# Four graph layers on eight cores: the last pair's projection unsplit, its residual on VectorE, more slots, new orders

### Which function is being tuned?

```python
def layer0_and_3(feats, adj, W, b, w_q, w_k):        # b_q, b_k left out
    fp = feats @ W + b
    logits = fp @ w_q + (fp @ w_k).T
    masked = logits + (1.0 - adj) * -1e9
    masked = where(masked >= 0, masked, 0.01 * masked)
    return softmax(masked) @ fp + feats

def layer1(x, adj, Wq, Wk, Wc, gamma, beta):
    scores = (x @ Wq + bq) @ (x @ Wk + bk).T / 16    # masked where adj == 0
    x = x + (softmax(scores) @ x) @ Wc
    return layernorm(x) * gamma + beta

def layer2(x, adj, Wq, Wk, Wv, w_g):                 # 8 heads of 32 features
    bias = x @ w_g[:D] + (x @ w_g[D:]).T + b_g + log(adj + 1e-9)
    attn = softmax(Q @ K.T / sqrt(32) + bias)        # one per head
    return concat(attn @ V) + x

x = layer3(layer2(layer1(layer0(x, adj), adj), adj), adj)
```

### What does the change do?

The residual of layer 2 for the two single graphs of the last pair (7 and 8) goes from GpSimd to VectorE, with its own semaphore. For these graphs ScalarE copies the whole transposed input as fp32 to a new buffer, `lo3` is left out, and `p3` multiplies fp32 by fp32 in two products instead of six fp32r ones. Layer 3's projections get two slots instead of one, `x3` three instead of two. All five lists and the table of banks are replaced.

```diff
-    "fp0": 2, "fp3": 1, "x1": 2, "x2": 3, "x3": 2, "y": 2,
+    "fp0": 2, "fp3": 2, "x1": 2, "x2": 3, "x3": 3, "y": 2,
...
 SYNC_ORDER = """
-table:0 w0:0 xt:1 xt:2 adj:0 adj:1 wk1:0 x:0 wq1:0 xt:3 xt:4 x:1 adj:2 w1c:0 w2k:0 adj:3 x:2 w2v:0 w2q:0 rows1:0
-rows2:0 x:3 w3:0 xt:5 x:4 xt:6 xt:7 adj:4 y:0 adj:5 adj:6 x:5 y:1 x:6 x:7 adj:7 y:2 y:3 y:4 y:5 y:6 y:7 y:8
+table:0 adj:0 w0:0 wk1:0 xt:1 wq1:0 adj:1 xt:2 w2q:0 x:0 xt:3 w1c:0 x:1 adj:2 adj:3 xt:4 w3:0 w2v:0 x:2 rows2:0 w2k:0
+rows1:0 xt:5 x:3 adj:4 x:4 xt:6 x:5 x:6 adj:5 adj:6 y:0 x:7 xt:7 adj:7 y:1 y:2 y:3 y:4 y:5 y:6 y:7 y:8
 """
 TENSOR_ORDER = """
-warm:0 sp0:0 cst:0 p0:0 p0b:0 sr0:0 kb0:0 p0:1 p0:2 kb0:1 pt0:0 cst1:0 pv0:0 comb:0 pt0:1 xt1:0 kb0:2 p0:3 pv0:1 tt1:0
...
-pt2_1:8 pt2_0:8 pt3:5 pv2:7 xt3:6 pt2_2:8 pt2_3:8 ot2:7 pv3:5 pv2:8 p3:6 ot2:8 kb3:6 xt3:7 xt3:8 p3:7 p3:8 kb3:7 pt3:6
-kb3:8 pv3:6 pt3:7 pt3:8 pv3:7 pv3:8
+warm:0 sp0:0 cst:0 p0:0 p0b:0 sr0:0 kb0:0 p0:1 cst1:0 kb0:1 pt0:0 comb:0 pv0:0 pt0:1 p0:2 xt1:0 pv0:1 p0:3 kb0:2 tt1:0
...
+pt2_1:8 pt3:4 pt2_3:8 pt2_0:8 pv2:7 xt3:6 pv3:4 ot2:7 pv2:8 p3:6 pt3:5 ot2:8 kb3:6 xt3:7 pv3:5 xt3:8 p3:7 p3:8 kb3:7
+pt3:6 kb3:8 pv3:6 pt3:7 pt3:8 pv3:7 pv3:8
...
+        xt3 = sb("xt3_sb", [P, C, G, P])
...
-                eng.wait_ge(drained[before[0]], before[1] + 1 + ends_apart)
+                left = s["hi3"] if before[0] == "xt3" and before[1] >= LAST else drained[before[0]]
+                eng.wait_ge(left, before[1] + 1 + ends_apart)
...
             def x_transposes(n, src, *src_done):
...
-                        ready(pe, done, pair)
+                        if n == 3 and pair >= LAST:
+                            ready(pe, s["last_x3"], pair - LAST)
+                        else:
+                            ready(pe, done, pair)
...
+                    elif n == 3 and pair >= LAST:
+                        ready(pe, s["hi3"], pair)
...
                     for part, g in enumerate(halves(n, pair)):
                         take_bank(pe, name, pair, part)
+                        if n == 3 and pair >= LAST:
+                            for c in range(C):
+                                last = pe.matmul(bank_of(name, pair, part)[:, 0:DX], xt3[:, c, g, :], wide[weight][:, c, :],
+                                                 start=(c == 0), stop=(c == C - 1))
+                            continue
                         last = split_products(bank_of(name, pair, part)[:, 0:DX],
...
-                    act.activation(at(xhi[n], pair)[:, :, span(n, pair)], src, ACT.Copy).then_inc(hi_done, 1)
+                    to = xt3 if n == 3 and pair >= LAST else at(xhi[n], pair)
+                    act.activation(to[:, :, span(n, pair)], src, ACT.Copy).then_inc(hi_done, 1)
...
-                        ready(dve, s["x3_ready"], pair)
+                        if pair >= LAST:
+                            ready(dve, s["last_x3"], pair - LAST)
+                        else:
+                            ready(dve, s["x3_ready"], pair)
...
+            def last_residual_sum2(pair):
+                ready(dve, drained["ot2"], pair)
+                ready(dve, s["x2_ready"], LAST)
+                if pair == LAST:
+                    read_out(dve, made["xt3"], pair, "x3")
+                    read_out(dve, drained["pv3"], pair, "x3")
+                gs = span(3, pair)
+                dve.tensor_tensor(at(x3, pair)[:, gs], at(o2, pair)[:, gs], at(x2, pair)[:, gs], ALU.add)\
+                   .then_inc(s["last_x3"], 1)
```

More of the change, by code:

```diff
@@ L76 @@
[L76 to L85, removed]
@@ L86 @@
-pt2_1:8 pt2_0:8 pt3:5 pv2:7 xt3:6 pt2_2:8 pt2_3:8 ot2:7 pv3:5 pv2:8 p3:6 ot2:8 kb3:6 xt3:7 xt3:8 p3:7 p3:8 kb3:7 pt3:6
-kb3:8 pv3:6 pt3:7 pt3:8 pv3:7 pv3:8
+warm:0 sp0:0 cst:0 p0:0 p0b:0 sr0:0 kb0:0 p0:1 cst1:0 kb0:1 pt0:0 comb:0 pv0:0 pt0:1 p0:2 xt1:0 pv0:1 p0:3 kb0:2 tt1:0
+xt1:1 xc1:0 kb0:3 s1:0 pt0:2 tt1:1 sp3:0 pt1:0 xc1:1 pv1:0 pt0:3 s1:1 pv0:2 p0:4 pt1:1 xt1:2 pv0:3 pv1:1 xc1:2 xt2:0
+tt1:2 xt1:3 qt2:0 kt2:0 v2:0 s1:2 cb2:0 sc:0 xt2:1 pt1:2 tt1:3 pv1:2 xc1:3 pt2_1:0 kt2:1 v2:1 qt2:1 s1:3 pt2_3:0 cb2:1
@@ new lines @@
+xt2:2 pt2_0:0 pt2_2:0 sc:1 pv2:0 pt1:3 kt2:2 ot2:0 pv1:3 v2:2 xt3:0 pt2_0:1 qt2:2 cb2:2 p3:0 pt2_3:1 kb3:0 kb0:4
+pt2_2:1 pt2_1:1 sc:2 xt2:3 pv2:1 p0:5 ot2:1 v2:3 pt0:4 kt2:3 pt3:0 xt3:1 pt2_3:2 pt2_2:2 pv0:4 p3:1 xt1:4 kb0:5 cb2:3
+pt2_1:2 kb3:1 qt2:3 tt1:4 pt2_0:2 sc:3 xc1:4 pv2:2 pt0:5 pv3:0 s1:4 ot2:2 pv0:5 p0:6 pt2_0:3 pt1:4 xt3:2 pt2_1:3 xt1:5
+pv1:4 pt2_3:3 p3:2 pt2_2:3 kb0:6 kb3:2 xc1:5 pv2:3 pt3:1 tt1:5 ot2:3 p0:7 s1:5 pt0:6 xt3:3 pv3:1 pt3:2 pv0:6 p3:3
+pt1:5 xt2:4 kb3:3 pv3:2 xt1:6 pv1:5 kt2:4 kb0:7 xc1:6 tt1:6 pt0:7 v2:4 pv0:7 qt2:4 s1:6 xt1:7 cb2:4 xt2:5 sc:4 pt1:6
@@ new lines @@
+tt1:7 xc1:7 pv1:6 s1:7 v2:5 pt3:3 pt2_2:4 kt2:5 pt2_3:4 cb2:5 pt2_0:4 pt1:7 qt2:5 pv1:7 pt2_1:4 xt2:6 sc:5 pv3:3 pv2:4
+v2:6 ot2:4 pt2_3:5 qt2:6 kt2:6 xt3:4 cb2:6 pt2_2:5 pt2_1:5 sc:6 xt2:7 pt2_0:5 p3:4 pv2:5 kt2:7 kb3:4 ot2:5 v2:7 qt2:7
+cb2:7 xt3:5 pt2_3:6 sc:7 pt2_1:6 pt2_0:6 pt2_2:6 p3:5 pt2_1:7 pv2:6 pt2_2:7 kb3:5 pt2_0:7 ot2:6 pt2_2:8 pt2_3:7
+pt2_1:8 pt3:4 pt2_3:8 pt2_0:8 pv2:7 xt3:6 pv3:4 ot2:7 pv2:8 p3:6 pt3:5 ot2:8 kb3:6 xt3:7 pv3:5 xt3:8 p3:7 p3:8 kb3:7
+pt3:6 kb3:8 pv3:6 pt3:7 pt3:8 pv3:7 pv3:8
@@ L88 @@
 """
 SCALAR_ORDER = """
[L91 to L104, removed]
+sr0c:0 w0hi:0 log:0 exp0:0 pt0c:0 hi0:2 exp0:1 whi0:0 mhi:0 hi0:3 pt0c:1 log:1 hi1:0 chi:0 tt1c:0 hi1:1 exp0:2 hi0:4
+xc1c:0 pt0c:2 exp1:0 pt1c:0 tt1c:1 exp0:3 xc1c:1 whi1:0 whi3:0 pt0c:3 whi2:0 exp1:1 pt1c:1 hi1:2 hi2:0 tt1c:2 hi0:5
@@ new lines @@
+xc1c:2 hi1:3 qt2c:0 kt2c:0 exp1:2 hi2:1 pt1c:2 exp2_1:0 tt1c:3 exp2_3:0 xc1c:3 exp2_2:0 exp2_0:0 pt2_1c:0 qt2c:1
+kt2c:1 pt2_3c:0 hi2:2 pt2_0c:0 pt2_2c:0 exp1:3 ot2c:0 pt1c:3 exp2_2:1 exp2_0:1 kt2c:2 log:2 hi3:0 pt2_0c:1 exp2_3:1
+exp2_1:1 qt2c:2 pt2_2c:1 pt2_3c:1 pt2_1c:1 log:3 hi2:3 exp3:0 ot2c:1 exp2_3:2 exp0:4 exp2_2:2 pt0c:4 pt3c:0 hi3:1
+kt2c:3 exp2_1:2 pt2_3c:2 log:4 hi1:4 exp2_0:2 pt2_1c:2 qt2c:3 hi0:6 tt1c:4 pt2_2c:2 exp0:5 pt2_0c:2 exp2_0:3 xc1c:4
+ot2c:2 pt0c:5 log:5 exp2_1:3 exp1:4 exp2_3:3 pt1c:4 pt2_0c:3 hi3:2 hi1:5 exp2_2:3 pt2_1c:3 pt2_3c:3 exp3:1 pt2_2c:3
@@ new lines @@
+hi0:7 ot2c:3 xc1c:5 exp0:6 tt1c:5 exp3:2 pt3c:1 pt0c:6 hi3:3 exp1:5 pt3c:2 hi2:4 pt1c:5 hi1:6 kt2c:4 exp0:7 pt0c:7
+xc1c:6 tt1c:6 qt2c:4 exp3:3 hi1:7 exp1:6 pt1c:6 hi2:5 log:6 tt1c:7 xc1c:7 exp2_0:4 exp2_2:4 exp2_3:4 pt3c:3 exp1:7
+pt2_2c:4 exp2_1:4 pt1c:7 pt2_0c:4 kt2c:5 qt2c:5 pt2_3c:4 pt2_1c:4 hi2:6 exp2_3:5 ot2c:4 exp2_2:5 exp2_0:5 exp2_1:5
+qt2c:6 pt2_3c:5 kt2c:6 hi3:4 pt2_1c:5 pt2_2c:5 hi2:7 log:7 pt2_0c:5 exp2_2:6 ot2c:5 exp2_1:6 exp2_3:6 kt2c:7 exp2_0:6
+qt2c:7 hi3:5 exp3:4 pt2_3c:6 pt2_1c:6 pt2_0c:6 exp2_1:7 pt2_2c:6 exp2_2:7 exp2_1:8 exp2_3:7 exp2_0:7 ot2c:6 exp2_2:8
@@ L105 @@
+pt2_2c:7 exp2_3:8 exp2_0:8 pt2_3c:7 pt3c:4 pt2_3c:8 pt2_2c:8 ot2c:7 hi3:6 ot2c:8 exp3:5 pt3c:5 hi3:7 hi3:8 exp3:6
+pt3c:6 exp3:7 exp3:8 pt3c:7 pt3c:8
 """
 VECTOR_ORDER = """
-ones:0 prods:0 cols0:0 consts:0 w0lo:0 qk0:0 p0c:0 z0:0 max0:0 qk0:1 bkcol:0 p0c:1 z0:1 consts2:0 max0:1 qk0:2 rinv0:0
-x1:0 cols1:0 p0c:2 mlo:0 rinv0:1 lo1:0 z0:2 x1:1 clo:0 max0:2 qk0:3 rinv0:2 row1:0 lo1:1 zm1:0 z0:3 p0c:3 rinv1:0
-max0:3 row1:1 sum1:0 stats1:0 zm1:1 rinv0:3 mean1:0 x1:2 xn1:0 rinv1:1 qk0:4 lo1:2 sum1:1 p0c:4 stats1:1 mean1:1 lo2:0
@@ L111 @@
[L111 to L124, removed]
+ones:0 prods:0 cols0:0 consts:0 qk0:0 z0:0 max0:0 p0c:0 qk0:1 bkcol:0 w0lo:0 z0:1 max0:1 consts2:0 p0c:1 rinv0:0
@@ new lines @@
+rinv0:1 x1:0 mlo:0 qk0:2 cols1:0 p0c:2 lo1:0 x1:1 qk0:3 clo:0 z0:2 p0c:3 max0:2 lo1:1 row1:0 rinv0:2 z0:3 zm1:0 max0:3
+cols3:0 row1:1 rinv1:0 sum1:0 stats1:0 zm1:1 mean1:0 x1:2 xn1:0 qk0:4 p0c:4 lo1:2 rinv0:3 rinv1:1 sum1:1 x1:3 stats1:1
+lo2:0 row1:2 mean1:1 lo1:3 xn1:1 ac2:0 v2c:0 zm1:2 bias2:0 sc1:0 sc3:0 rinv1:2 sc2:0 lo2:1 sum1:2 row1:3 stats1:2
+mean1:2 sc0:0 xn1:2 ac2:1 v2c:1 zm1:3 bias2:1 lo2:2 sc2:1 rinv2:0 rinv1:3 sc3:1 sc0:1 o2:0 sum1:3 stats1:3 sc1:1 ac2:2
+mean1:3 lo3:0 v2c:2 xn1:3 bias2:2 qk3:0 p3c:0 z3:0 max3:0 z0:4 sc1:2 sc3:2 lo2:3 rinv2:1 max0:4 sc2:2 rinv3:0 qk0:5
@@ new lines @@
+o2:1 rinv0:4 sc0:2 ac2:3 p0c:5 v2c:3 lo3:1 x1:4 qk3:1 p3c:1 lo1:4 bias2:3 z3:1 max3:1 z0:5 max0:5 rinv2:2 sc0:3 sc1:3
+row1:4 sc2:3 rinv0:5 sc3:3 y:0 zm1:4 o2:2 qk0:6 x1:5 rinv1:4 p0c:6 lo3:2 sum1:4 lo1:5 qk3:2 stats1:4 z3:2 mean1:4
+p3c:2 row1:5 z0:6 rinv3:1 xn1:4 rinv2:3 max0:6 max3:2 o2:3 rinv0:6 qk0:7 p0c:7 zm1:5 rinv3:2 lo3:3 y:1 rinv1:5 x1:6
+qk3:3 p3c:3 z3:3 lo2:4 y:2 lo1:6 sum1:5 z0:7 max0:7 row1:6 stats1:5 mean1:5 xn1:5 ac2:4 v2c:4 max3:3 rinv0:7 x1:7
+zm1:6 bias2:4 lo1:7 sc3:4 sc0:4 sc2:4 rinv1:6 row1:7 lo2:5 sum1:6 stats1:6 sc1:4 ac2:5 zm1:7 mean1:6 sm2_2:4 v2c:5
@@ new lines @@
+xn1:6 bias2:5 rinv1:7 sm2_0:4 rinv3:3 sm2_1:4 sm2_3:4 sum1:7 rinv2:4 stats1:7 lo2:6 sc3:5 y:3 mean1:7 sc2:5 sc0:5
+sc1:5 o2:4 sm2_3:5 xn1:7 ac2:6 sm2_2:5 v2c:6 sm2_1:5 bias2:6 sm2_0:5 lo3:4 rinv2:5 sc1:6 sc2:6 lo2:7 sc3:6 qk3:4 sc0:6
+p3c:4 sm2_2:6 sm2_1:6 o2:5 sm2_3:6 ac2:7 z3:4 v2c:7 max3:4 sm2_0:6 bias2:7 rinv2:6 lo3:5 rinv3:4 sc1:7 sc1:8 sc3:7
```

(19 more changed lines are left out.)

### Where does the old version spend its time?

How to read it: one execution, slowest core, us unless ns; L and a number is a source line. 1 busy time by engine, 2 the same in 40 slices (tenths; PEclk the granted TensorE clock), 3 DMA queues, 4 the chain that set the end, 5 groups by cost and what they waited for, 6 DMA issues and landing times. The chain is left out here.

```text
span 189.5 us, 5674 instructions; the slowest of 8 cores (187.1 to 189.5 us)
## 1 busy us (share of the span) xinstructions
PE 181.7 (96%) x1746; PEld 168.1 (89%) x1746; DVE 157.4 (83%) x675; ACT 139.1 (73%) x458; POOL 78.7 (42%) x90
## 2 busy tenths in 40 slices
PE   7999999999999999999899999999999999999882
PEld 7989999899998998999799999999988999987661
DVE  1477789888967989967788868987999999999984
ACT  2238479356999999996999763556989989799241
POOL 0074477798952261205552560852350540102300
PEclk9999999999999999999999999999999999999998
DMA  6967995200000000020253001000000001002103
GB/s 143 216 180 203 224 200 190 55 0 3 3 0 9 24 5 0 3 79 4 37 150 96 3 0 55 5 0 5 0 5 0 0 3 61 2 0 61 55 0 111
DMA packets 10332, 10.39 MB, mean 55 GB/s; under 512 B 704, under 2 KB 9024, under 8 KB 10304
## 3 DMA queue, kind: packets, MB, share of 16 engines
q1 hardware_dynamic: 10160, 9.78, 20.1%
q10 hardware_dynamic: 144, 0.26, 0.4%
HBM read 7.94 MB, written 2.10 MB: 53 GB/s over the span
## 5 line engine op out<-in xcount | busy, mean ns | idle before, releaser
L789 ACT ACTIVATE te_sb<-te_sb,nmax 128x128 f32<-128x128 f32 x128 | 45.2, 399 | 1.7 <-DVE nmax L1089 1.6
L1089 DVE CUSTOM_DVE_ANT_0 te_sb<-ps,pair_bias_sb 128x128 f32<-128x128 f32 x128 | 28.7, 285 | 1.4 <-PE ps L600 1.2
L733 ACT ACTIVATE e_sb<-leaky_sb,nmax 128x128 f32<-128x128 f32 x48 | 18.8, 395 | 8.8 <-DVE nmax L993 4.6
L1263 POOL TENSOR_TENSOR x<-o_sb,x 128x512 f32<-128x512 f32 (+1 forms) x9 | 10.5, 1166 | 34.2 <-DVE o_sb L1144 30.2
L719 ACT ACTIVATE xhi<-ps 128x512 fp32r<-128x512 f32 (+1 forms) x25 | 14.5, 581 | 8.9 <-PE ps L507 8.9
L611 PE MATMUL ps<-table,te_sb 128*128 128x128 f32 x128 | 18.2, 274 | 0.2 <-DVE o_sb L1144 0.2
L767 ACT ACTIVATE ptm_sb<-ps 128x512 f32<-128x512 f32 (+1 forms) x32 | 16.9, 568 | 1.7 <-PE ps L611 1.6
L921 DVE TENSOR_TENSOR xlo<-ps,xhi 128x512 fp32r<-128x512 f32 (+1 forms) x25 | 16.6, 663 | 1.8 <-ACT xhi L719 1.5
L576 PE MATMUL ps<-fp_sb,pt_sb 128*128 128x256 f32 x64 | 16.4, 387 | 0.3 <-ACT pt_sb L743 0.3
L507 PE MATMUL ps<-table,x 128*128 128x128 f32 x96 | 14.9, 276 | 0.9 <-POOL x L1263 0.8
L611 PEld LDWEIGHTS ps<-table,te_sb 128*128 128x128 f32 x128 | 14.5, 141 | 1.3 <-issue 0.7
(11 more groups left out here) (136 smaller groups left out, 558.5 us busy)
## 6 DMA issues: line engine op xcount, KB each, us to landing
x<-in_x SPq DMA_DIRECT2D x8, 256.0 KB, 6.4
xt<-in_x_turned SPq DMA_DIRECT2D x7, 256.0 KB, 5.8
out<-y SPq DMA_DIRECT2D x7, 256.0 KB, 2.4
adj<-in_adj SPq DMA_DIRECT2D x8, 128.0 KB, 5.2
rows<-in_later_rows SPq DMA_DIRECT2D x2, 256.0 KB, 10.2
xt<-in_x_turned ACTq DMA_DIRECT2D x1, 256.0 KB, 3.2
w<-in_fc_w_t SPq DMA_DIRECT2D x1, 256.0 KB, 4.1
te_sb<-in_Wk_t SPq DMA_DIRECT2D x1, 256.0 KB, 9.0
```

The costliest lines, as they stand in the source:

```text
L733: last = act.activation(at(e[n], pair)[:, g, :], at(lk[n], pair)[:, g, :], ACT.Exp, scale=scale, bias=at(nmax[n], pair)[:, g:g + 1], accum ...
L789: last = act.activation(at(te2, pair)[:, j, c, g, :], at(te2, pair)[:, j, c, g, :], ACT.Exp, scale=-1.0, bias=at(nmax2, pair)[:, j, c, g:g ...
L1089: last = dve.tensor_tensor_reduce(at(te2, pair)[:, j, c, g, :], bank_of(f"sc{j}", whole(pair))[:, (c * G + g) * P:(c * G + g + 1) * P], at ...
```

### How fast was the old version?

| | before |
|---|---|
| median of 3 runs | 190.86 us (190.67 to 214.48) |
| the profiled execution | 191.25 us |
| span in the profile, slowest core (of 187.1 to 189.5) | 189.5 us |
| granted clock, mean of each core | 0.996 to 1.0 |
| TensorE busy (weight loads) | 181.7 us, 96% (168.1 us) |
| VectorE busy | 157.4 us, 83% |
| ScalarE busy | 139.1 us, 73% |
| GpSimd busy | 78.7 us, 42% |
| HBM read and written | 7.94 MB and 2.10 MB |

### Faster or slower?

The edit cost 1.1% of the run time.

The changed kernel takes 192.86 us (median of 4 runs, 192.44 to 193.17) against 190.76 us before: 2.1 us more, a ratio of 1.0113 with a 95% interval of 1.0082 to 1.0143. It is slower, clear of the noise. A few runs of these kernels are much slower at a lower granted clock (one of before's four, 214.48 us): medians hold them, ratios and intervals leave them out. All eight spans lie between 190.2 and 191.3 us, at granted clocks of 0.995 to 1.0, so it is not one core's matter (before: 187.1 to 189.5 us).

The account below looks back on a forecast made before the run. TensorE, busy 181.69 of 189.50 us, was taken to set the time except in the last 9.5 us. About 0.7 us off the tail plus 0.7 us for orders and slots made 1.4 us: 189.5 us, between 187.6 and 191.2 us.

Parts of the forecast that it names:

- Everywhere else the new orders only permute the same matrix work: Whole span before the last 9.5 us: TensorE sets the time, so the change's named parts can pay only in the tail.
- 0.7 us of gain for orders and slots, by judgement: Whole kernel: extra slots free short waits and better orders close some TensorE idle time; 0.7 us saved, set by judgement.
- 0.7 us off the end for the residual, the low part and the unsplit products: Tail, last pair's dependent chain: 0.31 us plus 0.52 us saved, less 0.1 us, about 0.7 us off the end.
- The residual term: Tail, last graph's residual: VectorE takes about 0.42 us where GpSimd takes 0.73 us, 0.31 us less.
- The term for the low part: Tail, before the last products: they wait for ScalarE's copy alone, saving 0.42 us and about 0.1 us of handing over.
- The unsplit products: Tail, last graph's projection: unsplit fp32 takes 0.96 to 1.05 us against 0.96 us split; perhaps 0.1 us lost.
- The other side, 192.3 us: Early loads: weights go ahead of turned inputs and x, TensorE stalls 2 us or more, never won back; 192.3 us.

### Why was the prediction wrong?

The forecast was 189.5 us, 1.4 us faster, between 187.6 and 191.2 us; the kernel took 192.86 us, 2.1 us more than before, outside the range and the other way.

**The main cause.** The new lists place two VectorE operations beside GpSimd operations around 105 us, where they take 1.37 and 1.34 us in place of about 0.4 us. Everything behind them on VectorE comes late, and both things that TensorE needs for the scores of layer 1, pair 5, hang on it: ScalarE's copy, listed behind an exponential that waits for VectorE, and PSUM bank 2, which VectorE empties. TensorE, nearly full until then, stands 1.7 us on every core. With that place mended in after (the low part earlier, the copy ahead of the exponential, the read-out one step earlier) the kernel took 191.48 us, 1.4 us less than the 192.86 us of the change. That is about two thirds of the 2.1 us (1.3 us by the ratios to before, 1.0047 against 1.0113), and about half of the 2.7 us that the new lists cost by themselves. With one of the two operations alone brought back to its usual time the kernel took 192.0 us and the stand was 0.73 us; with ScalarE's copy alone moved ahead it took 192.44 us and the stand was 1.53 us.

**"Everywhere else the new orders only permute the same matrix work", plus 0.7 us of gain for orders and slots, by judgement.** This is the step that failed. The prediction allowed that new orders might lose a microsecond and still entered them as a gain. The matrix work was indeed the same (181.7 us busy in both), but the order decides which engine stands beside which and what queues in front of what. The lists and banks alone, on the old code with the new slots, took 193.35 us against 190.67 us: 2.7 us lost where 0.7 us was to be won. The 0.7 us was worked out from no row, and no run parts the slots from the rest. The lists of VectorE, ScalarE and GpSimd were in the diff and were not set against each other at any point.

**0.7 us off the end for the residual, the low part and the unsplit products.** Right in mechanism, too large in size. With the old lists kept, the named parts and slots took 190.33 us against 190.67 us, 0.34 us less; on the new lists they are worth 0.3 to 0.5 us. The residual term held: 0.30 us measured between the two transposes, 0.31 forecast. The term for the low part, 0.42 us and 0.1 us of handing over, less 0.1 us for the products, gave 0.22 us. It counted the whole time of the low part, but in before TensorE stood only 0.30 us in front of the last products; in the kernel with the old lists the two graphs' products run back to back, and the second graph's input is ready 0.38 us before TensorE can take it. The unsplit products cost 0.95 us a graph, as forecast. The two terms make 0.52 us in the trace of core 0, of about 0.7 us forecast; the times show 0.34 us, between 0.15 and 0.67 us.

**The other side, 192.3 us.** The prediction's strongest way to a slower kernel was that TensorE stalls early for 2 us or more because weights are loaded ahead of inputs. It is near in size by luck, and wrong in place. In the trace after, TensorE does wait 1.4 us for the first weight, but its first projection starts at 7.12 us against 7.00 us before, since warm-up and constants ended earlier; and at 103 us it was not behind before (0.3 us ahead, where two executions with the same lists differ by 0.6 us). The load of `xt:7`, which now stands behind a store, was moved back only together with the high and the low part made from it, so its own share in the loss isn't known.

**What stays open.** About 0.6 us remains between the mended kernel and before (1.0047, interval 1.0013 to 1.008). Against the old lists with the same unsplit projection, residual and slots (190.33 us) it is about 1 us, and its cause is not shown. The work between 126 and 132 us and waits of 0.5 to 0.6 us before `cb2:5`, `pt2_2:5` and `pt2_0:7`, are candidates; before has one of 0.7 us, before `sc:5`. Of the waits one was tried, 0.62 us at 127.7 us: with the maximum in front of it moved back it was gone, another of 0.77 us came in its place and the time was no better, 191.87 us. Not tried is the change of the orders at the main place without the earlier low part, so how the 1.4 us part between the long operations and the queueing is known only from the two single edits, 192.0 and 192.44 us.

### What carries over to other kernels?

When a diff replaces the lists of several engines, the sum of work tells nothing of the time: lay the engines' lists side by side and look for slow producers in front of the full engine. Before taking away the wait that a profile names, list all that the instruction waits for, the bank or slot it writes among them; here taking away the named wait shortened the stand by a fifth of a microsecond, since the bank had come free only 0.26 us before it. An operation that takes 0.42 us in one place and 1.34 us in another, on the same shape, may hold a wait inside its recorded time; look at what the neighbouring engine does at its start and end before moving it, since moved it may meet the next one.

### What did the runs show of the hardware?

Two kinds of VectorE operation, both from SBUF to SBUF, grew long beside GpSimd: the leaky maximum (two SBUF inputs) and the normalised rows (one SBUF input and two scalars). Started soon after a GpSimd add, subtraction or product of 128x512 elements, they took 1.34 to 1.48 us in place of 0.35 to 0.43 us; started later in one, they took less, 1.14 us for example. What stayed the same is the end. Over all cores of the eight profiled kernels (own calculation), 277 leaky maxima that began at least 0.09 us into such a GpSimd operation ended 0.28 to 0.35 us after it, and 116 normalised rows 0.15 to 0.16 us after it.

It also went the other way: four leaky maxima began less than 0.03 us after GpSimd's record did, and kept their 0.42 us, while the GpSimd subtraction took 1.59 us in place of its usual 1.29 us.

Not every VectorE operation was touched. The row maximum, a reduction from SBUF with one input, took 0.42 us each time, beside GpSimd or not. Nor was an operation that takes a tensor from PSUM: in after, core 0, VectorE's biased projection took its usual 0.69 us from 109.53 us on, inside GpSimd's residual from 109.45 to 110.72 us.

In the trace this waiting is inside VectorE's busy time. On the slowest core it is 2.2 of the 2.45 us by which VectorE looked busier with the same number of instructions.
